# A decoder layer on one core: inputs in one run per partition, the slot table later, unread products in the front, one subtraction on another engine

### Which function is being tuned?

```python
x = _layernorm(x + attn(x, Wq, bq, Wk, bk, Wv, bv, Wo, bo))       # 16 heads of 16, 4 kv heads, rope, causal
def xattn(h, token_ids, W):                                        # W = ctx, (4, 256, 256), used as Wg, Wu and Wd
    expert = minimum(clip(token_ids, 0, 12499) // 3125, 3)
    for e in range(4):
        y = (silu(h @ W[e].T) * (h @ W[e].T)) @ W[e].T
        out = where(expert == e, y, out)
x = _layernorm(x + xattn(x, tok, ctx))
x = _layernorm(x + relu(x @ W_up.T) @ W_down.T + sum(softmax(top2(x @ W_gate.T))) * (x @ W_expert))
```

### Which lines change?

Four things change together, and the lists of all five engines are in a new order.

- The host lays out `x_t`, `w_qk`, `w_v` and a repeated `b_v` so that every partition's share of a load is one contiguous run.
- The table `plan` (178 KB) is no longer among the first loads; `load_plan` comes later in SyncE's list. The 11 numbers that `plan` 0, 1 needs come in a small tensor `tile_at`.
- The step `fill` becomes one fp32 product of 128 x 128 by 128 x 256, and waits only for the first block of weights. Ten of them are in TensorE's list: five ahead of the first projection, four ahead of `project` 0, 3, one in the stage of the maxima.
- The step `rest` moves from GpSimd to VectorE. In VectorE's list the three `rope` steps and two `rest` steps of the first sequence now come ahead of `plan` 0, 1.

```diff
 "sync":
-  ("load_x", 0, 0), ("load_x", 1, 0), ("zero", 0, 0), ("fetch", 2, 0), ("move_high", 0, 1), ("move_mid", 0, 1), ("move", 0, 1), ("move", 0, 2), ("fetch", 3, 0), ("move_mid", 0, 2),
+  ("zero", 0, 0), ("load_x", 0, 0), ("fetch", 2, 0), ("move_mid", 0, 1), ("move_high", 0, 1), ("move", 0, 1), ("move", 0, 2), ("move_mid", 0, 2),
...
+  ("move_mid", 1, 0), ("fetch", 3, 0), ("load_plan", 0, 0), ("load_o", 0, 0), ("move_max", 0, 0),
 "tensor":
-  ("project", 0, 0), ("rank", 0, 0), ("project", 0, 1), ("project", 0, 2), ("project", 0, 3), ("project", 1, 0),
+  ("fill", 0, 0), ("fill", 0, 1), ("fill", 0, 2), ("fill", 0, 3), ("fill", 0, 4), ("project", 0, 0), ("project", 0, 1), ("project", 0, 2), ("rank", 0, 0),
+  ("fill", 0, 5), ("fill", 0, 6), ("fill", 0, 7), ("fill", 0, 8), ("project", 0, 3), ("project", 1, 0),
...
 "vector":
-  ("plan", 0, 0), ("rope", 0, 0), ("plan", 0, 1), ("rope", 0, 1), ("rope", 0, 2), ("value", 0, 0), ("rope", 1, 0),
+  ("plan", 0, 0), ("rope", 0, 0), ("rope", 0, 1), ("rope", 0, 2), ("rest", 0, 0), ("rest", 0, 1), ("plan", 0, 1), ("rest", 0, 2), ("value", 0, 0), ("rope", 1, 0),
...
 "gpsimd":
-  ("clear", 0, 0), ("rot", 0, 0), ("rest", 0, 0), ("low", 0, 0), ("rot", 0, 1), ("rot", 0, 2), ("rest", 0, 1), ("rest", 0, 2),
+  ("clear", 0, 0), ("rot", 0, 0), ("rot", 0, 1), ("rot", 0, 2), ("low", 0, 0), ("low", 0, 1), ("low", 0, 2),
...
-            load(w_qk[:, :, 0:P], w_qk_view[:, :, 0:P], ld["w_k"])
-            load(xt[:, :, 0, :], xt_view[:, :, 0, :], ld_xt[0])
+            load(w_qk[:, 0, :, :], w_qk_view[:, 0, :, :], ld["w_k"])
+            load(xt[:, 0, :, :], xt_view[:, 0, :, :], ld_xt[0])
...
-            load(plan[:, :], a["plan"], ld["places"])
+            load(tile_at[:, :], a["tile_at"], ld["places"])
...
-            load(bv_all[:, :, :], a["b_v"].rearrange("(o t n) -> o t n", o=1, t=1).to_broadcast([P, NT, KVW]),
+            load(bv_all[:, :, :], a["b_v"].rearrange("p (t n) -> p t n", t=NT),
                  ld["w_v"])
...
                     if i == 0:
-                        pe.wait_ge(ld["w_q1"], 16)
-                    for n in range(2):
-                        pe.matmul(sc_ps[n][:, 0:3 * P], w_qk[:, 0, 0:P], w_qk[:, 0, 0:3 * P], start=True, stop=True)
+                        pe.wait_ge(ld["w_k"], 16)
+                    pe.matmul(sc_ps[i % 2][:, 0:D], w_qk[:, 0, 0, :], w_qk[:, 0, :, :], start=True, stop=True)
...
+                elif name == "rest":                                  # VectorE's list
+                    rows = slice(0, P if i else KVW)
+                    dve.wait_ge(s["hi_part"], 3 * b + i + 1)
...
+                    dve.tensor_tensor(qk_rest[rows, i, :], qk_rot[rows, i, :], qk_parts[rows, c, 0, i, :],
+                                      ALU.subtract).then_inc(s["rest_done"], 1)
...
-                elif name == "rest":                                  # GpSimd's list
```

More of the change, by code:

```diff
@@ L87 @@
[L87 to L96, removed]
@@ new lines @@
+        ("move_mid", 1, 0), ("fetch", 3, 0), ("load_plan", 0, 0), ("load_o", 0, 0), ("move_max", 0, 0),
+        ("load_x", 1, 0), ("load_x", 2, 0), ("fetch_ex", 0, 0), ("fetch_ex", 0, 1), ("fetch_ex", 0, 2),
+        ("fetch_ex", 0, 3), ("fetch_ex", 0, 4), ("fetch_ex", 0, 5), ("fetch_ex", 0, 6), ("load_x", 3, 0),
+        ("move_max", 1, 0), ("move_high", 2, 0), ("move", 2, 0), ("move_mid", 2, 0), ("fetch_ex", 0, 7),
+        ("fetch_ex", 0, 8), ("fetch_ex", 0, 9), ("fetch_ex", 0, 10), ("fetch_ex", 1, 0), ("fetch_ex", 1, 1),
@@ new lines @@
+        ("move_high", 3, 0), ("move_mid", 3, 0), ("sort_in", 0, 0), ("move", 3, 0), ("fetch_ex", 1, 2),
+        ("fetch_ex", 1, 3), ("fetch_ex", 1, 4), ("move_max", 2, 0), ("fetch_ex", 1, 5), ("fetch_ex", 1, 6),
+        ("fetch_ex", 1, 7), ("fetch_ex", 1, 8), ("fetch_ex", 1, 9), ("fetch_ex", 1, 10), ("load_ffn", 0, 0),
+        ("sort_in", 1, 0), ("sort_out", 0, 0), ("sort_out", 0, 1), ("move_max", 3, 0), ("fetch_ex", 2, 0),
+        ("fetch_ex", 2, 1), ("fetch_ex", 2, 2), ("fetch_ex", 2, 3), ("fetch_ex", 2, 4), ("fetch_ex", 2, 5),
@@ new lines @@
+        ("fetch_ex", 2, 6), ("fetch_ex", 2, 7), ("fetch_ex", 2, 8), ("fetch_ex", 2, 9), ("fetch_ex", 2, 10),
+        ("fetch_ex", 3, 0), ("sort_out", 1, 0), ("sort_out", 1, 1), ("fetch_ex", 3, 1), ("fetch_ex", 3, 2),
+        ("sort_in", 2, 0), ("fetch_ex", 3, 3), ("fetch_ex", 3, 4), ("fetch_ex", 3, 5), ("fetch_ex", 3, 6),
+        ("store", 0, 0), ("fetch_ex", 3, 7), ("fetch_ex", 3, 8), ("fetch_ex", 3, 9), ("fetch_ex", 3, 10),
+        ("sort_out", 2, 0), ("sort_out", 2, 1), ("store", 0, 1), ("store", 1, 0), ("store", 1, 1), ("store", 2, 0),
@@ L100 @@
+        ("store", 2, 1), ("store", 3, 0), ("store", 3, 1),
     ),
     "tensor": (
[L102 to L105, removed]
@@ new lines @@
+        ("slots", 0, 0), ("project", 1, 3), ("project", 2, 0), ("project", 2, 1), ("max", 0, 0), ("max", 0, 1),
+        ("max", 0, 2), ("max", 0, 3), ("max", 0, 4), ("max", 0, 5), ("max", 0, 6), ("max", 0, 7), ("max", 0, 8),
+        ("max", 0, 9), ("max", 0, 10), ("max", 0, 11), ("project", 2, 2), ("maxrow", 0, 0), ("max", 1, 0),
+        ("max", 1, 1), ("fill", 0, 9), ("max", 1, 2), ("max", 1, 3), ("max", 1, 4), ("probs", 0, 0),
+        ("probs", 0, 1), ("max", 1, 5), ("probs", 0, 2), ("probs", 0, 3), ("max", 1, 6), ("probs", 0, 4),
@@ new lines @@
+        ("max", 1, 7), ("probs", 0, 5), ("probs", 0, 6), ("max", 1, 8), ("probs", 0, 7), ("max", 1, 9),
+        ("probs", 0, 8), ("max", 1, 10), ("probs", 0, 9), ("max", 1, 11), ("probs", 0, 10), ("probs", 0, 11),
+        ("maxrow", 1, 0), ("project", 2, 3), ("pv", 0, 0), ("pv", 0, 1), ("heads", 0, 0), ("probs", 1, 0),
+        ("probs", 1, 1), ("heads", 0, 1), ("project", 3, 0), ("project", 3, 1), ("attnt", 0, 0), ("probs", 1, 2),
+        ("project", 3, 2), ("attnt", 0, 1), ("probs", 1, 3), ("probs", 1, 4), ("wo", 0, 0), ("probs", 1, 5),
@@ new lines @@
+        ("wo", 0, 1), ("probs", 1, 6), ("probs", 1, 7), ("max", 2, 0), ("max", 2, 1), ("probs", 1, 8),
+        ("probs", 1, 9), ("max", 2, 2), ("probs", 1, 10), ("max", 2, 3), ("probs", 1, 11), ("max", 2, 4),
+        ("max", 2, 5), ("max", 2, 6), ("pv", 1, 0), ("pv", 1, 1), ("max", 2, 7), ("max", 2, 8), ("project", 3, 3),
+        ("heads", 1, 0), ("heads", 1, 1), ("max", 2, 9), ("max", 2, 10), ("attnt", 1, 0), ("attnt", 1, 1),
+        ("max", 2, 11), ("wo", 1, 0), ("wo", 1, 1), ("maxrow", 2, 0), ("gather", 0, 0), ("gather", 0, 1),
@@ new lines @@
+        ("max", 3, 0), ("max", 3, 1), ("expert", 0, 0), ("expert", 0, 1), ("probs", 2, 0), ("probs", 2, 1),
+        ("max", 3, 2), ("max", 3, 3), ("probs", 2, 2), ("hidt", 0, 0), ("max", 3, 4), ("probs", 2, 3),
+        ("max", 3, 5), ("probs", 2, 4), ("max", 3, 6), ("probs", 2, 5), ("max", 3, 7), ("probs", 2, 6),
+        ("max", 3, 8), ("probs", 2, 7), ("max", 3, 9), ("probs", 2, 8), ("hidt", 0, 1), ("probs", 2, 9),
+        ("max", 3, 10), ("max", 3, 11), ("probs", 2, 10), ("probs", 2, 11), ("down", 0, 0), ("maxrow", 3, 0),
@@ new lines @@
+        ("down", 0, 1), ("pv", 2, 0), ("pv", 2, 1), ("gather", 1, 0), ("gather", 1, 1), ("heads", 2, 0),
+        ("probs", 3, 0), ("probs", 3, 1), ("expert", 1, 0), ("expert", 1, 1), ("heads", 2, 1), ("probs", 3, 2),
+        ("probs", 3, 3), ("attnt", 2, 0), ("attnt", 2, 1), ("probs", 3, 4), ("hidt", 1, 0), ("probs", 3, 5),
+        ("wo", 2, 0), ("wo", 2, 1), ("hidt", 1, 1), ("probs", 3, 6), ("probs", 3, 7), ("down", 1, 0),
+        ("probs", 3, 8), ("x2t", 0, 0), ("probs", 3, 9), ("down", 1, 1), ("x2t", 0, 1), ("probs", 3, 10),
@@ new lines @@
+        ("probs", 3, 11), ("up", 0, 0), ("gate", 0, 0), ("gate", 0, 1), ("ffn", 0, 0), ("pv", 3, 0), ("pv", 3, 1),
+        ("heads", 3, 0), ("heads", 3, 1), ("gather", 2, 0), ("gather", 2, 1), ("attnt", 3, 0), ("attnt", 3, 1),
+        ("expert", 2, 0), ("expert", 2, 1), ("up", 0, 1), ("x2t", 1, 0), ("x2t", 1, 1), ("hidt", 2, 0),
+        ("hidt", 2, 1), ("wo", 3, 0), ("wo", 3, 1), ("down", 2, 0), ("down", 2, 1), ("gate", 1, 0),
+        ("gather", 3, 0), ("gate", 1, 1), ("gather", 3, 1), ("ffn", 0, 1), ("expert", 3, 0), ("expert", 3, 1),
@@ L166 @@
-        ("gate_exp", 3, 1), ("relu", 3, 1),
+        ("high", 0, 0), ("high", 0, 1), ("mid", 0, 0), ("high", 0, 2), ("mid", 0, 1), ("kmove", 0, 0),
+        ("kmove_high", 0, 0), ("mid", 0, 2), ("kmove_mid", 0, 0), ("high", 1, 0), ("high", 1, 1),
+        ("slot_row", 0, 0), ("high", 1, 2), ("mid", 1, 0), ("mid", 1, 1), ("mid", 1, 2), ("kmove_mid", 1, 0),
+        ("kmove", 1, 0), ("high", 2, 0), ("kmove_high", 1, 0), ("kmove_high", 2, 0), ("negate", 0, 0),
+        ("exp", 0, 0), ("exp", 0, 1), ("exp", 0, 2), ("exp", 0, 3), ("exp", 0, 4), ("exp", 0, 5), ("exp", 0, 6),
@@ new lines @@
+        ("exp", 0, 7), ("high", 2, 1), ("exp", 0, 8), ("exp", 0, 9), ("exp", 0, 10), ("exp", 0, 11),
+        ("negate", 1, 0), ("high", 2, 2), ("mid", 2, 0), ("mid", 2, 1), ("mid", 2, 2), ("heads_t", 0, 0),
```

(73 more changed lines are left out.)

138 lines of the change are left out of this document (38 added, 100 removed), and 24 rows, old and new, of the table ORDER.

### What did one profiled run look like?

One profiled execution on the slowest core, in us unless ns is written; L12 is line 12 of the kernel. 1 busy time (PEld: TensorE's weight loads), 2 busy tenths in 40 slices (PEclk: granted clock), 3 DMA queues, 4 the chain that ended last, 5 costly groups with the idle time before them and its releaser, 6 DMA issues.

```text
span 161.2 us, 3436 instructions
## 1 busy us (share of the span) xinstructions
PE 140.5 (87%) x1058; PEld 90.4 (56%) x1058; DVE 106.0 (66%) x278; ACT 71.9 (45%) x166; POOL 84.6 (52%) x143
## 2 busy tenths in 40 slices
PE   6587957949979997897999999999999999999970
...
DVE  1289897895683589922766597745056767765792
...
POOL 8053999448550289960573879845314444302512
PEclk9959997595699999999999999999999999999997
DMA  4937489939945884799945793722695670020021
GB/s 133 257 112 276 132 172 146 141 86 290 312 142 67 138 308 135 113 125 258 298 179 152 233 302 137 234 53 88 192 274 185 197 248 1 4 67 2 0 69 65
DMA packets 22434, 25.46 MB, mean 158 GB/s; under 512 B 3216, under 2 KB 16144, under 8 KB 22416
## 3 DMA queue, kind: packets, MB, share of 16 engines
...
## 4 chain that ended last, share of the span: by engine, by line
PE 29%; issue 23%; POOL 17%; DMA 10%; DVE 9%; SPq 3%; ACTq 3%; ACT 3%; POOLq 1%; DVEq 0%
POOL rstd L1113 6%; PE sc_ps L590 6%; DMA bv_all<-in_b_v 5%; PE max_ps L559 4%; POOL y_tok L1167 4%; DMA k_st<-qk_parts 3%; PE shared L415 3%; ACTq L395 3%; SPq L425 3%; POOL veps L1108 3%; DMA q_st<-qk_parts 2%; PE shared L378 2%; PE shared L625 2%; PE max_ps L550 2%; POOL probs L1175 2%
## 5 line engine op out<-in xcount | busy, mean ns | idle before, releaser
L988 DVE TENSOR_REDUCE mx<-max_ps 128x2 f32<-128x512 f32 (+1 forms) x48 | 31.8, 687 | 11.9 <-PE max_ps L559 11.5
L743 ACT ACTIVATE probs<-sc_ps 128x512 f32<-128x512 f32 x48 | 26.7, 596 | 11.4 <-PE sc_ps L590 9.7
L1175 POOL TENSOR_SCALAR_AFFINE_SELECT probs<-probs 128x512 f32<-128x512 f32 x32 | 19.8, 635 | 16.8 <-ACT probs L743 16.8
L1108 POOL TENSOR_SCALAR veps<-mv 128x1 f32<-128x1 f32 x24 | 5.8, 241 | 34.5 <-DVE mv L866 34.2
L415 PE MATMUL shared<-w_ex,xg 128*32 128x256 f32 x352 | 22.5, 381 | 0.0
L559 PE MATMUL max_ps<-k_st,q_st 96*128 96x128 bf16 (+1 forms) x128 | 20.9, 275 | 0.0
L590 PE MATMUL sc_ps<-q_st,k_st 97*128 97x512 bf16 x48 | 17.7, 414 | 0.2
L415 PEld LDWEIGHTS shared<-w_ex,xg 128*32 128x32 f32 x352 | 11.6, 110 | 9.2 <-issue 1.9
L559 PEld LDWEIGHTS max_ps<-k_st,q_st 96*128 96x128 bf16 x128 | 12.6, 108 | 5.3 <-issue 2.2
L1113 POOL TENSOR_TENSOR rstd<-veps,half_power 128x1 f32<-128x1 f32 x24 | 14.0, 585 | 2.1 <-POOL veps L1108 0.2
L1139 POOL TENSOR_TENSOR qk_rot<-rc,rs 128x256 f32<-128x256 f32 (+1 forms) x12 | 8.6, 726 | 12.0 <-ACT qk_parts L757 4.3
...
## 6 DMA issues: line engine op xcount, KB each, us to landing
...
```

The source lines that it names most:

```text
L743: act.activation(probs[:, i, :], sc_ps[n % 2][:, :], ACT.Exp, scale=SCALE)\
L988: dve.tensor_reduce(mx[:, c, int(u > 0), h:h + nh, g // 2], max_ps[n % 2][:, :].rearrange("p (h k) -> p h k", h=nh), AX.X, ALU.max).then_i ...
L1108: pool.tensor_scalar(veps[:, k, t:t + 1], mv[:, k, t, 1:2], EPS, None, ALU.add)\
L1175: pool.affine_select(out=block_p, in_=block_p, compare_op=ALU.is_ge, fill=0.0, base=0, pattern=[[0, R], [1, P]], channel_multiplier=-1)\
```

### What were the times without the change?

| what | value |
|---|---|
| time, median of 3 runs | 163.12 us |
| the profiled execution: its own time / its span | 162.93 us / 161.2 us |
| TensorE busy | 140.5 us (87%) |
| VectorE busy | 106.0 us (66%) |
| GpSimd busy | 84.6 us (52%) |
| ScalarE busy | 71.9 us (45%) |

### What happened to the run time?

New time over old: 1.018, so slower.

The changed kernel takes 165.48 us (median of 4 runs, 164.56 to 167.4) against 162.98 us (161.29 to 163.25) for the kernel before: a ratio of 1.018, 95% interval 1.011 to 1.025. It is slower by about 1.8%, and the interval leaves out 1; 2% faster was forecast. A median is taken over all executions of a kernel, while a ratio compares only the fast executions of both kernels, so the two need not agree.

The account below looks back on a forecast made before the run. TensorE was taken to bound the kernel from about 50 us, so front gains reach the end nearly whole; earlier loads and rotary products, less the costs of unread products and rests, net 3.5 us: 163.1 - 3.5 = 159.6 us, range 156.0 to 163.0.

Parts of the forecast that it names:

- the load of the value bias: Front: load issued at 5.75 us, landed at 13.14; contiguous runs and late slot table bring it forward some 3 us.
- The rotary products of the first sequence: Front, VectorE: with the plan moved behind them they run through and end about 2 us earlier, 13 instead of 15.
- the first maxima: Front: maxima start at 21.42 us, waiting on the k moves; forecast to come 2 to 3 us earlier.
- The second stop: Maxima stop again until 26.84 us on the q moves; gains less, since its rest now waits behind the plan.
- A net gain of 3.5 us in the front: Time won in the front, 3.5 us net, reaches the end nearly whole: 163.1 to 159.6 us.
- The row for TensorE: Profile reading behind the claimed bound: TensorE busy 19.56 of 20 us at full clock between 90 and 110 us.
- Twelve rests: Rest steps moved to VectorE, at most 0.65 us each, partly in its own full stretch; cost about 1 us.
- Five unread products: Fill products ahead of the first projection on TensorE: about 2.85 us, slipping it from 5.09 to about 7.9 us.
- The way to slower: VectorE carries the front's chain; all twelve rests in it (7.8 us) against 3.5 gained: about 167.4 us; slower 0.10.

### Why was the prediction wrong?

**The main cause of the loss.** The changed kernel is 1.8% slower (ratio 1.018, 1.011 to 1.025) because two VectorE steps that do the same work as before, `back` and `put` (five comparisons of a table with slot numbers), came to stand beside gapless rows of GpSimd work in a stretch in which VectorE has no slack (busy 59.0 of 62 us). They take 1.8 us undisturbed and took 9.6 us here; the first `back` alone lasted 4.84 us. With the two moved late in VectorE's list, and nothing else, the ratio was 0.9988 (0.9916 to 1.006): the loss is given back. The same move on the kernel before, where they cost 2.7 us and VectorE has gaps, gave nothing (1.0037). The move also takes 1.8 us of ordinary work out of the full stretch; no run timed that apart from the 7.8 us of waiting, but VectorE then waited 2.74 and 1.06 us where the two steps had stood, so the ordinary work would have fitted in. The prediction had no term for these steps.

**The step that failed in the front: the chain passes through the load of the value bias, and 3 us won there reach the end.** The size of the load's gain was right (it landed at 10.2 instead of 13.14 us) and the path was wrong. Value products started 1.7 us earlier in the changed kernel and 3.7 us earlier with the new loads alone in the old kernel, but with the loads alone the first maximum stood at 21.39 us against 21.42 and the time did not fall (163.71 against 162.51 us). VectorE's plan held the next rotary product at 11.94 us, as it had at 12.07. The chain of waits had named the bias as the last releaser; but that rotary product had started 1.07 us before the bias landed.

**The rotary products of the first sequence end 2 us earlier, so the first maxima come 2 to 3 us earlier.** The first half was right in size: 12.2 us against 15.1. The second half failed: the first product of the maxima stands at 22.31 us against 21.42, and VectorE's first maximum at 24.00 against 22.82. The plan, 3.3 us, only moved behind the rotary products: it delayed the third rest to 16.67 and held a bank of TensorE's results until 16.3. VectorE then had three rests and another rotary product ahead of the first maximum. That the order of VectorE's list is what held it is read from the trace; no run tested it alone.

**The second stop, at 26.84 us, gains less.** It vanished: the twelve maxima ran from 24.00 to 32.0 us with hardly a gap, so their end came 0.6 us earlier in spite of the late start.

**A net gain of 3.5 us in the front, which TensorE, the bound from 50 us on, passes on to the end.** By ScalarE's first copy of the heads the profiled execution of the changed kernel was 2.7 us ahead (45.83 against 48.54). That size was partly luck: two variants with the same front, whose lists differ from the changed kernel's only about there or later (`back` and `put` late, and six GpSimd additions late), were 0.3 and 0.6 us ahead (48.22 and 47.95), with the granted clock at 0.65 from 26.8 to 36.5 us. And what was won was not passed on: from there to the end the changed kernel took 116.8 us where the kernel before took 112.7, since VectorE and not TensorE was the bound up to 70 us. The row for TensorE was read at 90 to 110 us alone; from 60 to 70 us in the kernel before, VectorE was busy 9.28 and GpSimd 9.66 of 10 us, and TensorE 8.56.

**Twelve rests cost about 1 us.** They made 6.0 us of work, all of it in the stretch in which VectorE is full, so the term was probably too small; what they cost in time no run shows. But they are not the loss: it is given back with them in place (0.9988), and with them back on GpSimd the time was 165.49 us (1.0264), with GpSimd busy 18.30 of 20 us behind 50 us.

**Five unread products delay the first projection to 7.9 us.** The estimate was good: it started at 7.04 us in the profiled execution of the changed kernel, where the products took 2.3 us, but at 7.97, 7.99 and 8.43 in three variants that leave TensorE's list as it is, where they took 3.0 to 3.5 us. What the sum left out is what the ten products give back: without them the granted clock was 0.69 and 0.84 from 13 to 27 us, with them 1.00, and TensorE was busy 141.2 us without and 141.6 us with them. The time without them (1.0111, 0.9988 to 1.0233) cannot be told from that of the changed kernel.

**The way to slower that was named** (VectorE carries the front's chain) was the right engine with the wrong load on it: it was given a chance of 0.10, although the sum itself added twelve instructions to VectorE's front.
